# Row maxima of the selected attention in tiles of four heads, keys of eight heads on chip, and one read for each head

## What was changed

Query columns of a head are now 160 different slots, without the overlap of two tiles of 80. Four heads form a group. Their maxima are ten tiles of 128 rows: two for each head's first 128 query columns, and two in which the remaining 32 columns of the four heads stand under each other. One chain, one turn and one pair of copies serve a group, and the order of the work goes by groups. Keys of odd groups are held in the buffer that the full attention uses for its queries. The scratch is laid out by channel and by the six rows of parts, so each part is written as often as it is used, and a head is one transfer of 96 rows.

```diff
-Q_PARTS = (0, 0, 1, 0, 2, 1)
-K_PARTS = (0, 1, 0, 2, 0, 1)
+SAME_Q = ((0, 3), (3, 5), (5, 6))
...
-            o.scr_k = nc.dram_tensor("scr_k" + nx, (3, D, L), BF16, kind="Internal").ap()
+            o.scr_k = nc.dram_tensor("scr_k" + nx, (D, 6, L), BF16, kind="Internal").ap()
...
+            def spread_parts(dst, src, same, done):
+                for part, (j0, j1) in enumerate(SAME_Q):
+                    parts = src[:, part:part + 1, :].to_broadcast([src.shape[0], j1 - j0, src.shape[2]]) if same else src[:, 0:j1 - j0, :]
+                    sp.dma_start(dst[:, j0:j1, :], parts).then_inc(done, 16)
...
-            def load_head(dst, scr, h, parts, done):
-                for j in range(6):
-                    sp.dma_start(dst[DH * j:DH * j + DH, h % KRING, :], scr[parts[j], h * DH:(h + 1) * DH, :]).then_inc(s[done], 16)
+            def load_head(dst, scr, h, done):
+                sp.dma_start(dst[0:KP, h % KRING, :], scr[h * DH:(h + 1) * DH, :, :].rearrange("p j n -> (p j) n")).then_inc(s[done], 16)
...
-                    if m >= KRING:
-                        sp.wait_ge(s["st0"], p * 72 + 3 * (m - KRING + 1))
-                    load_head(KS, o.scr_k0, h, K_PARTS, KR[h % KRING])
+                    if m >= 2 * GROUP:
+                        sp.wait_ge(s["st0"], p * 72 + 3 * (m - 2 * GROUP + 1))
+                    g = m // GROUP
+                    load_head(KG[g % 2], o.scr_k0, h, KGR[g % 2][h % KRING])
...
+                    if x < 2 * GROUP:
+                        ins = nc.tensor.matmul(S[n % 2][:, :], o.QS0[0:KP, (g * GROUP + x // 2) % H, 0:P], keys[:, x // 2, :], start=True, stop=True)
+                    else:
+                        for r in range(GROUP):
+                            ins = nc.tensor.matmul(S[n % 2][r * REST:(r + 1) * REST, :], o.QS0[0:KP, (g * GROUP + r) % H, P:2 * QP], keys[:, r, :], start=True, stop=True)
+                    ins.then_inc(s["units0"], 1)
...
+                for g in range(GROUPS):
+                    n = 3 * GROUP * g
+                    maxima0(g + 1, 0, 3)
+                    exps0(n)
+                    exps0(n + 1)
+                    maxima0(g + 1, 3, 4)
+                    exps0(n + 2)
+                    exps0(n + 3)
+                    maxima0(g + 1, 4, 5)
+                    if g:
+                        pv0(2 * g - 1)
...
+                    exps0(n + 10)
+                    exps0(n + 11)
+                    pv0(2 * g)
+                    maxrow0(g + 1)
...
+                    A_(rows[:, :, 0:P], MT[KP:KP + 2, 0:GROUP * P].rearrange("p (h n) -> p h n", h=GROUP), ACT.Copy)
+                    A_(rows[:, :, P:2 * QP], MT[KP:KP + 2, GROUP * P:(GROUP + 1) * P].rearrange("p (h n) -> p h n", h=GROUP), ACT.Copy).then_inc(s["mcopied"], 1)
...
+                for g in range(GROUPS):
+                    for x in range(MAXIMA0):
+                        n = MAXIMA0 * g + x
+                        ve.wait_ge(s["units0"], p * MAXIMA0 * GROUPS + n + 1)
+                        v.tensor_reduce(nmp[:, x // 2, x % 2:x % 2 + 1], S[n % 2][:, :], AX.X, ALU.max).then_inc(s["reduced0"], 1)
...
+                    chain(base, g, P, GROUP + 1, 1)
```

More of the change, by code:

```diff
@@ L233, in build @@
             o.D2 = [o.O, o.S]
-            o.scr_k0 = nc.dram_tensor("scr_k0" + nx, (3, D, L), BF16, kind="Internal").ap()
-            o.scr_k = nc.dram_tensor("scr_k" + nx, (3, D, L), BF16, kind="Internal").ap()
-            o.scr_q = nc.dram_tensor("scr_q" + nx, (3, D, L), BF16, kind="Internal").ap()
-            o.scr_q0 = nc.dram_tensor("scr_q0" + nx, (3, D, 2 * QP), BF16, kind="Internal").ap()
-        scr_m = nc.dram_tensor("scr_m", (3, D, MSP), BF16, kind="Internal").ap()
+            o.scr_k0 = nc.dram_tensor("scr_k0" + nx, (D, 6, L), BF16, kind="Internal").ap()
+            o.scr_k = nc.dram_tensor("scr_k" + nx, (D, 6, L), BF16, kind="Internal").ap()
+            o.scr_q = nc.dram_tensor("scr_q" + nx, (D, 6, L), BF16, kind="Internal").ap()
+            o.scr_q0 = nc.dram_tensor("scr_q0" + nx, (D, 6, 2 * QP), BF16, kind="Internal").ap()
+        scr_m = nc.dram_tensor("scr_m", (D, 6, MSP), BF16, kind="Internal").ap()
         slot_i = Er[:, 2560:2560 + 2 * QP].bitcast(I32).rearrange("p (a n) -> p a n", a=2)
@@ L249, in build @@
         w2 = slots[0].R[0:CH, 0:2 * F].rearrange("p (t f) -> p t f", t=2)
-        names = """loaded consts tokens outproj h1 logit expz score srow_turned srow_copied picks rank_turned pt gathersel nts
+        names = """qones loaded consts tokens outproj h1 logit expz score srow_turned srow_copied picks rank_turned pt gathersel nts
             units0 reduced0 units reduced rowmax mturned mcopied acc0 ctxr accout st0 ex0 pv0 ctxn ctxt ctxtc att atts
@@ L261, in cm, with heads_of @@
             return w.rearrange("(c p) n -> p c n", p=p)
-        def stack(scr, c, part):
-            return scr[part, c * CH:(c + 1) * CH, :].rearrange("(h p) n -> p h n", p=DH)
+        def heads_of(scr, c):
+            return scr[c * CH:(c + 1) * CH, :, :].rearrange("d j n -> (d j) n").rearrange("(h q) n -> q h n", q=KP)
         def at(p, o, count, n):
@@ L284, in build @@
         SUMS0 = [[MTf, MTf, MTf], [z.R2[0], z.R2[1], z.S]]
-        SUMS0_AT = (13, 14, 15)
+        GROUP = 4
+        GROUPS = HEADS // GROUP
+        REST = 2 * QP - P
+        MAXIMA0 = 2 * GROUP + 2
+        ROWS = GROUPS + HEADS
+        SUMS0_AT = {2: 0, 5: 1, 7: 2}
+        KG = [KS, QS]
+        KGR = [KR, QR]
+        LOADS0 = HEADS // (2 * KRING)
+        LOADS = LOADS0 + HEADS // KRING
         @block.sync
@@ L320, in _ @@
             loads.append(n[0])
+            def spread_parts(dst, src, same, done):
+                for part, (j0, j1) in enumerate(SAME_Q):
+                    parts = src[:, part:part + 1, :].to_broadcast([src.shape[0], j1 - j0, src.shape[2]]) if same else src[:, 0:j1 - j0, :]
+                    sp.dma_start(dst[:, j0:j1, :], parts).then_inc(done, 16)
             sp.wait_ge(s["pd"], 2)
             for c in range(2):
-                sp.dma_start(scr_m[:, c * CH:(c + 1) * CH, :].rearrange("a r n -> r a n"), splm[:, :, c, :]).then_inc(s["mw"], 16)
-            sp.wait_ge(s["mw"], 32)
+                spread_parts(scr_m[c * CH:(c + 1) * CH, :, :], splm[:, :, c, :], False, s["mw"])
+            sp.wait_ge(s["mw"], 96)
             for c in range(2):
-                for j in range(6):
-                    sp.dma_start(ksm[DH * j:DH * j + DH, 6 * c:6 * c + 6, :], stack(scr_m, c, K_PARTS[j])).then_inc(s["mr"], 16)
-            def load_head(dst, scr, h, parts, done):
-                for j in range(6):
-                    sp.dma_start(dst[DH * j:DH * j + DH, h % KRING, :], scr[parts[j], h * DH:(h + 1) * DH, :]).then_inc(s[done], 16)
+                sp.dma_start(ksm[0:KP, 6 * c:6 * c + 6, :], heads_of(scr_m, c)).then_inc(s["mr"], 16)
+            def load_head(dst, scr, h, done):
+                sp.dma_start(dst[0:KP, h % KRING, :], scr[h * DH:(h + 1) * DH, :, :].rearrange("p j n -> (p j) n")).then_inc(s[done], 16)
             def write(p, o, scr, c, src, lo, done):
                 sp.wait_ge(o.s["lo"], p * 14 + lo)
-                sp.dma_start(scr[:, c * CH:(c + 1) * CH, :].rearrange("a r n -> r a n"), src).then_inc(o.s[done], 16)
+                spread_parts(scr[c * CH:(c + 1) * CH, :, :], src, scr is o.scr_q, o.s[done])
             def keys0(p, o, heads):
@@ L342, in keys0 @@
                     m = o.x * H + h
-                    sp.wait_ge(o.s["kw0" if h < 6 else "kw1"], p * 32 + 16)
-                    if m >= KRING:
-                        sp.wait_ge(s["st0"], p * 72 + 3 * (m - KRING + 1))
-                    load_head(KS, o.scr_k0, h, K_PARTS, KR[h % KRING])
+                    sp.wait_ge(o.s["kw0" if h < 6 else "kw1"], p * 96 + 48)
+                    if m >= 2 * GROUP:
+                        sp.wait_ge(s["st0"], p * 72 + 3 * (m - 2 * GROUP + 1))
+                    g = m // GROUP
+                    load_head(KG[g % 2], o.scr_k0, h, KGR[g % 2][h % KRING])
             def heads1(p, o, heads):
@@ L351, in heads1 @@
                     c = h // 6
-                    sp.wait_ge(o.s[("kw0", "kw1")[c]], p * 32 + 32)
+                    sp.wait_ge(o.s[("kw0", "kw1")[c]], p * 96 + 96)
                     if m < KRING:
@@ L356, in heads1 @@
                         sp.wait_ge(s["stile"], p * NSTEP + STEPS * (m - KRING) + 9)
-                    load_head(KS, o.scr_k, h, K_PARTS, KR[h % KRING])
-                    sp.wait_ge(o.s[("qw0", "qw1")[c]], p * 16 + 16)
-                    load_head(QS, o.scr_q, h, Q_PARTS, QR[h % KRING])
+                    load_head(KS, o.scr_k, h, KR[h % KRING])
+                    sp.wait_ge(o.s[("qw0", "qw1")[c]], p * 48 + 48)
+                    load_head(QS, o.scr_q, h, QR[h % KRING])
             for p in range(NPAIR):
@@ L369, in _ @@
                     for c in range(2):
```

(140 more changed lines are left out.)

## The computation

```python
k = max(1, int(round(ROUTE_FRAC * l)))          # 154 of 1024
_, idx = jax.lax.top_k(-scores, k)
q = (normed @ Wq + bq).reshape(b, l, H, dh)
kk = (normed @ Wk + bk).reshape(b, l, H, dh)
logits = jnp.einsum('blhd,bmhd->bhlm', q, kk) / jnp.sqrt(jnp.float32(dh))
probs = jax.nn.softmax(logits, axis=-1)
ctx = jnp.einsum('bhlm,bmhd->blhd', probs, v)
merged = jnp.where(attn_mask[..., None], attn_out, mix_out)
```

## The kernel as it stood

| what | value |
|---|---|
| median of 3 runs | 2092.15 us (2085.96 to 2094.51) |
| the profiled execution | 2091.71 us, span 2089.9 us |
| busy over the span | TensorE 82%, VectorE 69%, ScalarE 46% |
| the chain that ended last | TensorE 64%, VectorE 28%, ScalarE 3% |
| window 226 to 330 us (selected stage, first pair) | TensorE 83.14, VectorE 79.06, ScalarE 42.63 us, granted clock 0.85 |
| window 1243 to 1343 us (second pair) | TensorE 80.30, VectorE 76.44, ScalarE 42.20 us, granted clock 0.86 |
| window 226 to 242 us | granted clock 0.59 |
| window 254 to 308 us | granted clock 0.94, DMA engines 22% busy |

### One profiled run, no edit

One profiled execution on the slowest core, in us unless ns is written; L12 is line 12 of the kernel. 1 busy time (PEld: TensorE's weight loads), 2 busy tenths in 40 slices (PEclk: granted clock), 3 DMA queues, 4 the chain that ended last, 5 costly groups with the idle time before them and its releaser, 6 DMA issues.

```text
span 2089.9 us, 27559 instructions
## 1 busy us (share of the span) xinstructions
PE 1704.3 (82%) x9834; PEld 957.4 (46%) x9834; DVE 1434.7 (69%) x3304; ACT 961.2 (46%) x1371; POOL 120.0 (6%) x163
## 2 busy tenths in 40 slices
PE   1686878898999999974466968789989999999445
PEld 1265547665333434363244654575633433335423
DVE  3757685215889898767768578740469898984876
ACT  0421341214677777831531324312347777776153
POOL 5010000000000000005011000000000000000100
PEclk9966897899899999996568678969989999999756
DMA  6001220002211010001000212000131010100000
GB/s 139 0 6 56 48 50 1 0 1 72 64 25 31 24 31 24 9 1 29 2 31 0 61 25 55 20 0 0 34 87 32 24 31 24 31 16 1 0 1 30
DMA packets 57644, 58.48 MB, mean 28 GB/s; under 512 B 27063, under 2 KB 35556, under 8 KB 57510
## 3 DMA queue, kind: packets, MB, share of 16 engines
q1 hardware_dynamic: 55894, 53.57, 10.1%
q0 software_dynamic: 1616, 3.16, 0.7%
HBM read 38.51 MB, written 18.16 MB: 27 GB/s over the span
## 4 chain that ended last, share of the span: by engine, by line
PE 64%; DVE 28%; ACT 3%; issue 3%; SPq 1%; DMA 1%; POOL 0%; DVEq 0%; ACTq 0%
PE PV L841 9%; PE ST L825 8%; PE S L791 6%; PE ST L737 4%; DVE nmp L1423 4%; PE ST L536 4%; PE MT L791 3%; PE PV L850 2%; DVE Er L1509 2%; PE PV L656 2%; DVE st L1311 2%; PE S L748 2%; DVE R L1529 1%; DVE amax L1530 1%; PE ST L563 1%
## 5 line engine op out<-in xcount | busy, mean ns | idle before, releaser
L1146 ACT ACTIVATE Er<-ST 128x1024 f32<-128x1024 f32 x384 | 377.1, 1021 | 105.7 <-PE ST L825 105.4
L1485 DVE TENSOR_REDUCE nmp<-S 128x1 f32<-128x512 f32 x514 | 337.6, 683 | 30.7 <-PE S L791 30.7
L825 PE MATMUL ST<-QS,KS 100*128 100x512 bf16 x768 | 218.0, 385 | 0.3
L841 PE MATMUL PV<-Er,V 128*17 128x512 f32 x1536 | 211.7, 600 | 0.0
L791 PE MATMUL S<-KS,QS 96*128 96x512 bf16 x514 | 183.3, 392 | 0.8
L1485 DVE TENSOR_REDUCE nmp<-MT 128x1 f32<-128x512 f32 x254 | 173.5, 683 | 13.5 <-PE MT L791 13.5
L1423 DVE TENSOR_REDUCE nmp<-S 80x1 f32<-80x512 f32 x192 | 120.1, 679 | 25.9 <-PE S L626 24.4
L791 PEld LDWEIGHTS S<-KS,QS 96*128 96x128 bf16 x514 | 48.3, 98 | 154.8 <-DVE nmp L1485 105.6
L436 POOL TENSOR_SCALAR tp<-mv 128x8 f32<-128x8 f32 x20 | 5.2, 259 | 1800.2 <-DVE mv L1315 1800.2
L626 PE MATMUL S<-KS,QS 96*80 96x512 bf16 x192 | 80.0, 448 | 34.1 <-DVE nmp L1423 31.4
L1113 ACT ACTIVATE Er<-ST 128x480 f32<-128x480 f32 x144 | 65.3, 527 | 83.5 <-PE ST L643 83.5
(11 more groups left out here) (382 smaller groups left out, 3337.4 us busy)
## 6 DMA issues: line engine op xcount, KB each, us to landing
KS<-scr_k SPq DMA_DIRECT2D x576, 32.0 KB, 1.8
scr_k<-R SPq DMA_DIRECT2D x16, 576.0 KB, 3.9
QS<-scr_q SPq DMA_DIRECT2D x288, 32.0 KB, 1.8
scr_q<-R SPq DMA_DIRECT2D x8, 576.0 KB, 3.7
out_dram<-HS SPq DMA_DIRECT2D x8, 384.0 KB, 2.8
QS<-scr_q SPq DMA_DIRECT2D x48, 30.0 KB, 1.9
wf<-in_L_ffn_W_dram SPq DMA_DIRECT2D x2, 576.0 KB
scr_q<-small SPq DMA_DIRECT2D x8, 90.0 KB, 2.0
```

The costliest lines, as they stand in the source:

```text
L825: ins = nc.tensor.matmul(ST[i % 2][:, (kt % 2) * HALF:(kt % 2 + 1) * HALF], KS[0:KP + 4, k, kt * P:(kt + 1) * P], QS[0:KP + 4, k, half * H ...
L841: ins = nc.tensor.matmul(PV[row:row + VC, :], slots[h // H].V[:, kt, h % H, :], E[:, step % RING, (kt % 2) * HALF:(kt % 2 + 1) * HALF], st ...
L1146: A_(E[:, g, :], ST[i % 2][:, :], ACT.Exp).then_inc(s["exps"], 1)
L1485: v.tensor_reduce(nmp[:, u // 2, u % 2:u % 2 + 1], bank, AX.X, ALU.max).then_inc(s["reduced"], 1)
```

## Forecast, written ahead of the run

VectorE's row maxima were taken to bound the selected attention (104 and 100 us); six groups of 9.5 us, 57, plus about 20 outside give about 78 us, saving 48 together: 2046 us, between 2025 and 2072; faster 0.91.

## On the chip

Change in run time: -2.6%.

The kernel takes 2037.49 us (median, 2034.34 to 2037.62) against 2092.82 us before, a ratio of 0.9737 with a 95% interval of 0.9724 to 0.9749: 55 us less.

What follows compares the result with a forecast made beforehand.

Steps and rivals of the forecast that it cites:

- VectorE's maxima set the pace before: Selected attention: VectorE's row maxima pace the chain, 3.43 us a head; 16 reductions and four chains for four heads, 13.7 us.
- a maximum over 128 rows costs what one over 80 rows costs: VectorE, selected attention: a maximum costs the same with 80 or 128 partitions filled, 679 against 683 ns.
- The sum for a group: Four heads, selected attention: VectorE 6.8 us, ScalarE 6.7, TensorE 8.4 at full clock; with stalls 9.5 us a group.
- six equal groups and twenty us around them: Selected attention: six groups 57 us, filling and tail about 20 us; stage about 78 us, saving 26 and 22 us.
- the clock might stay low through the stage: Strongest opposing case: TensorE at low clock, about 17 us a group, doubled writes delay full attention; near 2110 us, slower 0.03.
- The doubled writes: Scratch writes ahead of the full attention: doubled bytes may give back a microsecond or two.
- the transfers matter little: Selected attention's key reads: one issue a head instead of six, same bytes; they were not on this chain.
- the allowance for stalls: Selected attention, group of four heads: stalls included, 9.5 us taken, where TensorE needs 8.4 us.

## Afterwards

### Why the prediction was right, and where it was not

**The main cause.** The kernel is 55 us faster because VectorE has fewer row maxima to take in the selected attention (ten reductions for a group of four heads instead of 16), and because the keys of a group come in four issues instead of 24. Both are needed, as the four kernels show (ratio to the kernel before):

| | six transfers for a head | one transfer for a head |
|---|---|---|
| maxima head by head | 1 | 1.001 |
| maxima in groups of four heads | 1.0111 | 0.9737 |

Grouping with six transfers put TensorE idle for 6 us at each group's edge, and a group took 17.3 us where it takes 9.8 with one. When the new layout was kept and only the read was cut into six, the time was 2114.69 us, so the number of issues is the cause of that loss and not the layout. In the chain of four heads VectorE's part fell from 8.4 to 2.6 us and TensorE's from 5.0 to 4.4. What the fewer reductions, the one chain of small operations, the new order of the work and the keys of eight heads each give was not taken apart.

**That VectorE's maxima set the pace before** was right in the main. With each reduction over half the columns and all else as before, four heads fell from 13.7 to 11.1 us and the kernel from 2090 to 2050.93 us. But the 13.7 us that the prediction set against VectorE's 6.8 was the time of a chain through two engines: VectorE was busy for 11.7 us of it.

**That a maximum over 128 rows costs what one over 80 rows costs** was right: 684 against 679 ns. The Trainium skill, "VectorE: DVE Perf Modes", section "Why `tensor_reduce` can't reduce along partition axis", calls each of the 128 partition lanes an independent pipeline; the trace agrees with that by these two numbers.

**The sum for a group.** I forecast 6.8 us of VectorE, 6.7 of ScalarE, 8.4 of TensorE and 9.5 us for the whole. Measured were 6.80, 6.08, 8.02 and 9.83 us. The forecast of six equal groups and twenty us around them came out too long: the selected attention took 73.9 and 73.5 us instead of 78, and saved 28 and 27 us instead of 26 and 22. In the first pair 9 of the 28 us came in the four heads beside which VectorE also divides, a term that the sum did not have: they took 10.75 us at a granted clock of 1.00 instead of 19.86 at 0.83. That the clock might stay low through the stage did not come true: it was 0.58 in the first 20 us and 1.00 in the 54 after. The 2110 us named for that case were nearly met when the reads were cut into six, by another road: the wait for the issues came first, and the low clock after it.

**The doubled writes** were feared for a microsecond or two; the way from the end of the first pair's stage to the full attention grew from 207.1 to 207.5 us.

**The step that failed** is "the transfers matter little", which I had read from a chain in which no read of keys stood. That was true of the old order, where the layout with the single transfer gained nothing by itself (2091.64 us). But 24 issues, 0.46 us from one to the next, are 11 us for four heads: they fitted into the old 13.7 us and do not fit into 9.5. The run with shorter reductions met this limit without any grouping. The new order also makes its own demand: the keys for the next group of maxima go into the buffers of the group two earlier, which come free only as that group's exponentials are worked off, and the next group's first tile waited for all four heads. Eight heads of keys did not hide that. Even with one transfer a head, the last read stood on the chain at about 2.35 us, and at three edges in the first pair TensorE stood idle for 1.2 to 1.3 us waiting for it. With a wait for each head instead the kernel took 2025.56 us and a group 8.73 us. So the 9.83 us of a group came near my 9.5 partly by luck, through a wait for the keys that the allowance for stalls did not name.

### What to carry to other kernels

A resource that is off the chain is off the chain of that order only: when work is regrouped, work out again when each buffer comes free and how many issues stand between that moment and the next use, and multiply by the time of one issue. Here that product, 11 us for four heads, was hidden while four heads took 13.7 us. Rows of an operand that are always read together belong together in memory, so that they are one issue; that may gain nothing by itself and still decide whether the next change gains. A wait for the first of a group's operands should name that operand, not the whole group.

### What the runs showed of the hardware

With six reads for each head the queue that issues the transfers was the limit while the DMA engines were 19% busy: 24 reads of 32 KB took 12.19 us to issue, 0.51 us each on the average. A read of 32 KB occupied the queue for 0.42 us in the median. A read of 192 KB occupied it for 0.30 us where it came after a wait (the keys of the selected attention) and for 0.43 in the median of the full attention's queries. So the larger read is not slower to issue, only to land, 2.6 us against 1.8. The Trainium skill, "DMA: Bandwidth & Descriptors", section "Anatomy of one DMA — SWDGE (gpsimd) path", gives a fixed 2.0 us and the bytes at 436 GB/s for transfers issued by GpSimd; estimated by it, 192 KB would land after 2.45 us and 32 KB after 2.08, near the 2.6 and 1.8 us measured here for transfers from another queue. It is the landing that this describes, and the landing was the small part: 1.8 us behind 12.19 us of issues.

Waiting cost twice. With TensorE idle for 6 us at a group's edge, the granted clock was 0.50 (1.2 GHz) in the 6.5 us after it and 1.00 (2.4 GHz) in the 4.8 us after those. In that group the same matmuls were busy for 10.8 us, instead of 8.0 in the changed kernel, where the clock of a group was 1.00 throughout.
